# Second attention: source score moved into the Wh product and onto ScalarE, P divided by GpSimd, relu and sum in one VectorE pass, loops unrolled

## The chip, the cores and the metric

The kernel runs on one core of a Trainium2 chip, as one program on five engines: TensorE (PE, with its weight loads PEld), VectorE (DVE), ScalarE (ACT), GpSimd (POOL) and SyncE (SP), which issues the transfers. The metric is the device time of one execution in microseconds.

## The reference

128 graphs of 128 nodes with 128 features each go through four layers, each added to its input: a graph attention (L0), a linear layer, a second graph attention (L1), and a mixture of experts. Each layer begins with a normalisation. The second attention, which the change concerns:

```python
    def _L1_gnn_ref(h, adj, W, a):
        F_out = W.shape[1]
        Wh = jnp.einsum('bnf,fo->bno', h, W)
        src = Wh @ a[:F_out, 0]
        dst = Wh @ a[F_out:, 0]
        e = jax.nn.leaky_relu(src[:, :, None] + dst[:, None, :], negative_slope=0.2)
        scores = jnp.where(adj > 0, e, jnp.float32(NEG_BIG))
        attention = jax.nn.softmax(scores, axis=2)
        h_prime = jnp.einsum('bij,bjo->bio', attention, Wh)
        return jax.nn.relu(h_prime)
    ...
    x = x + _L1_gnn_ref(_layernorm(x, axis=-1), adj, L1_gnn_W, L1_gnn_a)
```

The layer after it needs the mean over the nodes of each graph of the normalised x, from which `route` picks the experts.

## The kernel before

All of x lies in SBUF (`m.X`) from the first layer on, as do the masks (`m.MASK`). The stages `make_weights`, `layer0`, `linear`, `layer1`, `route` and `experts` follow each other, each a block in which every engine has a program of its own; the engines meet through semaphores. The work goes by groups of four graphs (512 columns), 32 groups. Each engine's program is a row of frames, and `f.live(lag)` in frame t handles group t - lag. The order inside a frame is written out by hand and is the order in which that engine works; no scheduler changes it. `run_frames` writes the first and last frames out and loops over the rest, four frames a turn; `run_straight` writes all out. Signs of the scores are turned round, so that the row maximum is a minimum.

In `layer1` group s passes as follows.

- VectorE takes statistics of x for two groups in its even frames (`statistics`, L275) and works out 1/sqrt(var) in 14 small steps (`Rstd.step`, L126 to L143, called `chain`), seven in each frame. Each step waits for the one before. The same 14 steps serve the statistics after the layer (the upper half of the columns), `BEHIND` pairs later, for the means.
- GpSimd makes z (`make_z`, L294). TensorE, frame s: transposes z (L287). ScalarE copies zT (L853).
- TensorE, frame s+1: destination score (L812) and source score (L815) into the same bank, then Wh (L821). ScalarE copies Wh (L884) into `xv`.
- VectorE, frame s+5: four masked minima (L929: score from PSUM plus mask, and the row minimum), one small pass `nmax` (L935), the leaky pass `l_s` (L937).
- ScalarE: exponentials with row sums (L302). TensorE, frame s+3: transposes of P (L287 on `sb_p_s`), ScalarE copies pT (L870), TensorE multiplies with Wh (L830) into one of two banks.
- VectorE, frame s+7: reciprocal of the sums (L917). ScalarE: relu of the product times the reciprocal (L862). VectorE, frame s+8: adds it to X (L945). SP copies the group of X (L775), and TensorE, frame s+8, sums over nodes with 1/sqrt(var) as moving operand (L839) into one bank for all graphs.

So TensorE's frame t stands beside VectorE's frame t+4: both hold the score of group t-1. In VectorE's odd frames the statistics after the layer close the frame, and those of the next two groups open the even frame after it. At the end VectorE waits for all means and copies them (L958); `route` starts from there.

## Time and profile before

| | us |
|---|---|
| median of three runs | 749.12 |
| lowest and highest | 743.87, 749.64 |
| the profiled execution, its own time | 745.15 |
| its span (between the first and the last instruction) | 743.1 |
| TensorE busy | 668.3 (90%) |
| VectorE busy | 612.8 (82%) |
| ScalarE busy | 460.1 (62%) |
| GpSimd busy | 358.3 (48%) |
| second attention, VectorE's first statistics to the copy of the means | 267.8 to 450.3 |

Busy times are the union of an engine's instructions. A stretch of the timeline is laid against the execution's own 745.15. In the timeline an instruction's length includes the part in which the next one already runs; how fast an engine gets on is seen from start to start.

### The profile page before, as it was taken

How to read it: one execution, taken by the hardware profiler on the slowest of the kernel's cores; microseconds unless marked ns; L12 is line 12 of the kernel's file. 1: busy time of each engine (PE TensorE's matmuls, PEld its weight loads, DVE VectorE, ACT ScalarE, POOL GpSimd, SP SyncE). 2: the span in 40 equal slices, each digit the busy share in tenths (PEclk: the TensorE clock that was granted, in tenths of full speed). 3: DMA queues.
4: the chain of work that ended last, by engine and by line, in shares of the span. 5: the costliest groups of instructions: out<-in, count | busy, mean ns of one | idle time of the engine just before them, and what ended most of it. 6: DMA issues, size and time to landing. Idle time of an engine off the chain costs nothing. (4 is left out here: it accounts for less than half of the span.)

```text
span 743.1 us, 20501 instructions
## 1 busy us (share of the span) xinstructions
PE 668.3 (90%) x5305; PEld 621.3 (84%) x5306; DVE 612.8 (82%) x2477; ACT 460.1 (62%) x1287; POOL 358.3 (48%) x644
## 2 busy tenths in 40 slices
PE   4799999999979779999999984899999999989990
PEld 3588989898868767898989883899999998889990
DVE  2888888889689989988888684357999988888998
ACT  0278787787768738877777850335656555555553
POOL 0477777777545444444343101244655555555442
PEclk9899999999999999999999985799999999999995
DMA  6683434220100001212121210333344443334533
GB/s 206 179 241 107 140 110 129 68 84 30 58 1 0 0 29 52 80 71 79 70 85 71 78 72 1 104 101 114 121 142 135 143 126 123 117 113 120 146 87 99
DMA packets 90931, 71.18 MB, mean 96 GB/s; under 512 B 6508, under 2 KB 82038, under 8 KB 90742
## 3 DMA queue, kind: packets, MB, share of 16 engines
q1 hardware_dynamic: 89844, 70.22, 30.5%
q8 instruction: 23, 0.38, 0.2%
q10 hardware_dynamic: 1026, 0.27, 0.2%
q14 instruction: 38, 0.31, 0.2%
HBM read 28.98 MB, written 8.45 MB: 50 GB/s over the span
## 5 line engine op out<-in xcount | busy, mean ns | idle before, releaser
L294 POOL TENSOR_SCALAR sb_z<-sb_X,sb_rstd_both,sb_shift_both 128x128 f32<-128x128 f32 x256 | 122.6, 492 | 125.3 <-DVE sb_shift_both L143 37.0
L1189 PE MATMUL banks<-sb_zT,sb_MASK 128*128 128x128 f32 x1024 | 138.0, 279 | 8.2 <-DVE sb_MASK L1281 8.1
L1263 ACT ACTIVATE sb_uT<-banks 128x512 f32<-128x512 f32 x128 | 76.4, 597 | 99.2 <-PE banks L1189 99.2
L1202 PE MATMUL banks<-sb_w2x,sb_uT 128*128 x1024 | 136.9, 277 | 0.4 <-issue 0.2
L1189 PEld LDWEIGHTS banks<-sb_zT,sb_MASK 128*128 128x128 f32 x1024 | 126.0, 194 | 10.6 <-issue 7.8
L1202 PEld LDWEIGHTS banks<-sb_w2x,sb_uT 128*128 128x128 f32 x1024 | 125.1, 193 | 1.8 <-issue 1.3
L1164 POOL TENSOR_TENSOR sb_xv<-sb_z,sb_e_s 128x512 f32<-128x512 f32 x32 | 41.0, 1282 | 134.2 <-issue 104.9
L302 ACT ACTIVATE sb_p_s<-sb_l_s,sb_nmax 128x128 f32<-128x128 f32 x256 | 100.3, 409 | 4.6 <-DVE sb_l_s L937 3.7
L417 POOL TENSOR_SCALAR sb_h_s<-sb_p_s,sb_rden,sb_nought 128x128 f32<-128x128 f32 x128 | 68.8, 551 | 46.9 <-DVE sb_rden L578 44.4
L294 POOL TENSOR_SCALAR sb_z<-sb_X,sb_rstd,sb_shift 128x128 f32<-128x128 f32 x128 | 58.3, 467 | 30.1 <-DVE sb_shift L143 30.1
L287 PE MATMUL banks<-sb_consts,sb_z 128*128 128x128 f32 x384 | 60.5, 281 | 9.6 <-POOL sb_z L294 7.5
L1243 ACT ACTIVATE sb_xv<-sb_MASK,sb_shift,sb_rstd 128x128 f32<-128x128 f32 x128 | 57.9, 484 | 12.4 <-DVE sb_shift L143 12.4
L1325 DVE SCALAR_TENSOR_TENSOR sb_t_s<-banks,sb_weight,sb_xv 128x128 f32<-128x128 f32 x128 | 43.9, 343 | 25.4 <-PE banks L1202 24.4
L1281 DVE COPY sb_MASK<-sb_w1x 128x256 f32 x132 | 49.8, 440 | 15.1 <-issue 10.3
L287 PEld LDWEIGHTS banks<-sb_consts,sb_z 128*128 128x128 f32 x384 | 47.0, 150 | 11.0 <-POOL sb_z L294 5.5
L553 DVE CUSTOM_DVE_ANT_0 sb_t_s<-banks,sb_mask 128x128 f32<-128x128 f32 x128 | 34.6, 283 | 22.7 <-PE banks L456 18.7
L302 ACT ACTIVATION_READ_ACCUMULATOR sb_p_s<-sb_l_s,sb_nmax 128x1 f32 x256 | 52.5, 205 | 0.0
L319 DVE BATCH_NORM_STATS2 sb_all_stats<-sb_X 128x6 f32<-128x256 f32 (+1 forms) x128 | 51.1, 417 | 0.6 <-PEq L155 0.5
L467 PE MATMUL banks<-sb_xv,sb_pT 128*128 128x128 f32 x256 | 49.5, 275 | 0.0
L929 DVE CUSTOM_DVE_ANT_0 sb_t_s<-banks,sb_mask 128x128 f32<-128x128 f32 x128 | 36.4, 284 | 15.4 <-PE banks L815 13.1
L275 DVE BATCH_NORM_STATS2 sb_stats_both<-sb_X 128x6 f32 (+1 forms) x128 | 44.6, 421 | 3.0 <-DVE sb_shift_both L143 1.1
L815 PEld LDWEIGHTS banks<-sb_src_w,sb_zT 128*128 128x128 f32 x256 | 33.8, 193 | 15.8 <-issue 15.8
(208 smaller groups left out, 1602.2 us busy)
## 6 DMA issues: line engine op xcount, KB each, us to landing
sb_MASK<-sb_w1x SPq DMA_DIRECT2D x124, 128.0 KB, 2.0
sb_X<-in_x SPq DMA_DIRECT2D x32, 256.0 KB, 3.4
sb_adj_in<-in_adj SPq DMA_DIRECT2D x32, 256.0 KB, 3.5
sb_x_copy<-sb_X SPq DMA_DIRECT2D x32, 256.0 KB, 2.3
sb_e_s<-d_b SPq DMA_DIRECT2D x32, 256.0 KB, 3.4
out_x<-sb_adj_in SPq DMA_DIRECT2D x32, 256.0 KB, 2.3
sb_MASK<-sb_mask SPq DMA_DIRECT2D x32, 128.0 KB, 3.1
sb_mask<-sb_MASK SPq DMA_DIRECT2D x32, 128.0 KB, 2.0
```

Source lines behind the costliest of these rows:

```text
L275: v.bn_stats(stats[:, GRP * u + j:GRP * u + j + 2, :].rearrange("p a b -> p (a b)"), x[:, bass.ds(first + j * D, 2 * D)].rearrange("p (g d ...
L287: i = pe.transpose(to[:, j * D:(j + 1) * D], of[:, j * D:(j + 1) * D], ident)
L294: i = pool.tensor_scalar(z[:, j * D:(j + 1) * D], m.X[:, bass.ds(s * W + j * D, D)], rstd[:, j:j + 1], shift[:, j:j + 1], ALU.mult, ALU.add)
L302: i = act.activation(m.p_s[:, q, j * D:(j + 1) * D], m.l_s[:, q, j * D:(j + 1) * D], ACT.Exp, bias=m.nmax[:, q, j:j + 1], scale=-1.0, accu ...
L319: v.bn_stats(m.all_stats[:, bass.ds(s * GRP + j, 2), :].rearrange("p a b -> p (a b)"), m.X[:, bass.ds(s * W + j * D, 2 * D)].rearrange("p ...
L417: i = pool.tensor_scalar(p_norm[:, q, c], m.p_s[:, q, c], m.rden[:, q, j:j + 1], m.nought[:, :], ALU.mult, ALU.add)
L467: i = pe.matmul(bk[:, H_B + q, c], m.pT[:, q, c], m.xv[:, k, j, D:2 * D], start=False, stop=True)
L1189: i = pe.matmul(bk[:, H_B + j % 2, n * P:(n + 1) * P], m.w1_top[:, q, TOPK * j + n // CH, (n % CH) * P:(n % CH + 1) * P], m.zT[:, q, j * D ...
L1202: i = pe.matmul(bk[:, Y_B + j, n * D:(n + 1) * D], m.g_s[:, j % 2, (n * CH + c) * P:(n * CH + c + 1) * P], w2[:, bass.ds(e[n] + c * D, D)] ...
L1243: act.activation(m.f_s[:, k, c], m.o_s[:, k, c], ACT.Identity, bias=m.shift[:, r, GRP * odd + j:GRP * odd + j + 1], scale=m.rstd[:, r, GRP ...
L1263: act.activation(m.g_s[:, j % 2, :], bk[:, H_B + j % 2, :], ACT.Gelu).then_inc(g_ready, 1)
L1281: i = v.tensor_copy(m.w1_top[:, q, n, :], w1[:, bass.ds(e[n], FF)])
```

## The change

Only `layer1`, its weights and `BEHIND` change.

- The source score is no longer four products of its own. Its weight column is the 129th column of `wc`, so Wh and source score come from one product (L820), over two banks. ScalarE copies both to `xv` (L864) and then adds the source score, as its bias operand, to the destination score while it moves that from PSUM to `t_s` (L872). VectorE's masked minima (L928) read `t_s` in SBUF. They wait for ScalarE (`t_ready`) in place of TensorE (`s_done`).
- GpSimd multiplies P with the reciprocal of its sums (L790) before the transposes of P, which move from TensorE's lag 3 to lag 4, and the product with them. The relu on ScalarE goes.
- The product has one bank (`O_B` 7) in place of two. VectorE reads it in one pass, maximum with 0 and sum with X (L905), first in its frame, at lag 9.
- The means read X itself (L838) at lag 10; the copies of X on SP's queue go. `BEHIND` is 6.
- All engines' loops of this stage are written out. In ScalarE's frame the copy of Wh and the additions now come before the exponentials.

On VectorE, at the end of an odd frame and the start of the even one after it, in the steady stretch; before:

```order
L935 SCALAR_TENSOR_TENSOR sb_nmax<-sb_nmin 128x4 [waits b_p_ready,b_s_read]
L937 SCALAR_TENSOR_TENSOR sb_l_s<-sb_t_s 128x512
L141 TENSOR_TENSOR sb_rt_both<-sb_stats_both,sb_rstd_both 128x16 [waits b_rstd_done]
L945 TENSOR_TENSOR sb_X<-sb_X,sb_h_s 128x512 [waits b_h_done]
L143 TENSOR_SCALAR sb_shift_both<-sb_rt_both 128x16 [waits b_rstd_done]
L275 BN_STATS sb_stats_both<-sb_X 128x6 [waits b_x_done,b_rstd_done]
L275 BN_STATS sb_stats_both<-sb_X 128x6 x3
L275 BN_STATS sb_stats_both<-sb_X 128x6 [waits b_rstd_done]
L275 BN_STATS sb_stats_both<-sb_X 128x6 x3
L917 RECIPROCAL sb_rden<-sb_sums 128x4 [waits b_stats_done,b_stats3_done,b_h_done,b_p_ready]
L126 TENSOR_SCALAR sb_var_both<-sb_stats_both 128x16
L929 ISA sb_t_s,sb_nmin<-banks,sb_mask 128x128 [waits b_mask_in1,b_s_done,b_l_ready]
```

The same place after:

```order
L934 SCALAR_TENSOR_TENSOR sb_nmax<-sb_nmin 128x4 [waits b_p_ready,b_s_read]
L936 SCALAR_TENSOR_TENSOR sb_l_s<-sb_t_s 128x512
L141 TENSOR_TENSOR sb_rt_both<-sb_stats_both,sb_rstd_both 128x16 [waits b_rstd_done]
L143 TENSOR_SCALAR sb_shift_both<-sb_rt_both 128x16 [waits b_rstd_done]
L275 BN_STATS sb_stats_both<-sb_X 128x6 [waits b_rstd_done,b_x_done]
L275 BN_STATS sb_stats_both<-sb_X 128x6 x3
L905 SCALAR_TENSOR_TENSOR sb_X<-banks,sb_X 128x512 [waits b_o_done]
L911 RECIPROCAL sb_rden<-sb_sums 128x4 [waits b_pn_ready,b_p_ready]
L275 BN_STATS sb_stats_both<-sb_X 128x6 [waits b_rstd_done]
L275 BN_STATS sb_stats_both<-sb_X 128x6 x3
L126 TENSOR_SCALAR sb_var_both<-sb_stats_both 128x16 [waits b_stats3_done,b_stats_done]
L928 ISA sb_t_s,sb_nmin<-sb_t_s,sb_mask 128x128 [waits b_mask_in1,b_t_ready]
```

The pass on X moved from between the chain's last steps to between the two sets of statistics, and the reciprocal with it; the minima wait for ScalarE.

On TensorE, one frame of the steady stretch after the change (in the frame before, L815 stood behind L812, and L830 waited for `b_h_done`, two groups back):

```order
L287 MATMUL banks<-sb_consts,sb_z 128x128 [waits b_zT_copied,b_z_ready]
L287 MATMUL banks<-sb_consts,sb_z 128x128 x3
L287 MATMUL banks<-sb_consts,sb_h_s 128x128 [waits b_pT_copied,b_pn_ready]
L287 MATMUL banks<-sb_consts,sb_h_s 128x128 x3
L816 MATMUL banks<-sb_zT,sb_dst_w 128x512 [waits b_t_ready,b_zT_copied]
L820 MATMUL banks<-sb_wc,sb_zT 128x129 [waits b_wh_copied]
L820 MATMUL banks<-sb_wc,sb_zT 128x129 x3
L830 MATMUL banks<-sb_xv,sb_pT 128x128 [waits b_x_done,b_pT_copied]
L830 MATMUL banks<-sb_xv,sb_pT 128x128 x3
L838 MATMUL banks<-sb_rstd_both,sb_X 128x1 [waits b_x_done,b_rstd_done]
```

The product L830 now waits for VectorE's pass on the group just before.

The core of the diff:

```diff
-            mark(v.tensor_copy(m.wc[:, :], bank(5, D)))
+            mark(v.tensor_copy(m.wc[:, 0:D], bank(5, D)))
...
-            mark(v.tensor_copy(m.src_w[:, :], bank(2, D)))
+            mark(v.tensor_copy(m.wc[:, D:D + 1], bank(2, D)[:, 0:1]))
...
-BEHIND = 5
+BEHIND = 6
...
-        T_B, PT_B, WH_B, S_B, MEAN_B, O_B = 0, 1, 2, 3, 5, 6
+        T_B, PT_B, WH_B, S_B, MEAN_B, O_B = 0, 1, 2, 4, 6, 7
+        MEAN, O = bk[:, MEAN_B, 0:GRAPHS], bk[:, O_B, :]
+        wh_src = bk[:, WH_B:WH_B + 2, 0:2 * (D + 1)].rearrange("p b (j n) -> p b j n", j=2)
...
-                if f.live(8):
-                    s, k = f.group(8), f.slot(8, 4)
-                    sp.wait_ge(x_done, s + 1)
-                    hold(sp, m)
-                    if f.past(8, 4):
-                        sp.wait_ge(mean_done, s - 3)
-                    sp.dma_start(m.x_copy[:, k, :], grp(m.X, s)).then_inc(x_copied[k], 16)
...
+                if f.live(4):
+                    s, q = f.group(4), f.slot(4, 2)
+                    pool.wait_ge(rden_done, s + 1)
+                    if f.past(4, 2):
+                        pool.wait_ge(pt_done, s - 1)
+                    for j in range(GRP):
+                        c = slice(j * D, (j + 1) * D)
+                        i = pool.tensor_scalar(p_norm[:, q, c], m.p_s[:, q, c], m.rden[:, q, j:j + 1],
+                                               m.nought[:, :], ALU.mult, ALU.add)
+                    i.then_inc(pn_ready, 1)
...
-                if f.live(3):
-                    s, q = f.group(3), f.slot(3, 2)
-                    pe.wait_ge(p_ready, s + 1)
-                    if f.past(3, 1):
+                if f.live(4):
+                    s, q = f.group(4), f.slot(4, 2)
+                    pe.wait_ge(pn_ready, s + 1)
+                    if f.past(4, 1):
                         pe.wait_ge(pT_copied, s)
-                    transpose_graphs(pe, bk[:, PT_B, :], m.p_s[:, q, :], m.ident, pt_done)
+                    transpose_graphs(pe, bk[:, PT_B, :], p_norm[:, q, :], m.ident, pt_done)
                 if f.live(1):
                     s, q = f.group(1), f.slot(1, 2)
                     pe.wait_ge(zT_copied, s + 1)
                     if f.past(1, 2):
-                        pe.wait_ge(s_read, GRP * (s - 1))
-                    pe.matmul(bk[:, S_B + q, :], m.dst_w[:, :], m.zT[:, q, :], start=True, stop=False)
-                    for j in range(GRP):
-                        c = slice(j * D, (j + 1) * D)
-                        i = pe.matmul(bk[:, S_B + q, c], m.zT[:, q, c], m.src_w[:, :], start=False, stop=j == GRP - 1)
-                    i.then_inc(s_done, 1)
+                        pe.wait_ge(t_ready, s - 1)
+                    pe.matmul(bk[:, S_B + q, :], m.dst_w[:, :], m.zT[:, q, :], start=True, stop=True).then_inc(s_done, 1)
                     if f.past(1, 1):
                         pe.wait_ge(wh_copied, s)
                     for j in range(GRP):
-                        c = slice(j * D, (j + 1) * D)
-                        i = pe.matmul(bk[:, WH_B, c], m.zT[:, q, c], m.wc[:, :], start=True, stop=True)
+                        i = pe.matmul(wh_src[:, j // 2, j % 2, :], m.zT[:, q, j * D:(j + 1) * D], m.wc[:, :],
+                                      start=True, stop=True)
                     i.then_inc(wh_done, 1)
-                if f.live(3):
-                    s, q, k = f.group(3), f.slot(3, 2), f.slot(3, 4)
+                if f.live(4):
+                    s, q, k = f.group(4), f.slot(4, 2), f.slot(4, 4)
                     pe.wait_ge(pT_copied, s + 1)
-                    if f.past(3, 2):
-                        pe.wait_ge(h_done, s - 1)
+                    if f.past(4, 1):
+                        pe.wait_ge(x_done, s)
                     for j in range(GRP):
                         c = slice(j * D, (j + 1) * D)
-                        i = pe.matmul(bk[:, O_B + q, c], m.pT[:, q, c], m.xv[:, k, j, D:2 * D],
-                                      start=True, stop=True)
+                        i = pe.matmul(O[:, c], m.pT[:, q, c], m.xv[:, k, j, D:2 * D], start=True, stop=True)
                     i.then_inc(o_done, 1)
-                if f.live(8):
-                    s, k = f.group(8), f.slot(8, 4)
-                    pe.wait_ge(x_copied[k], 16 * (f.it - 1))
-                    p = f.pair(8 + f.k % 2)
+                if f.live(10):
+                    s = f.group(10)
+                    p = f.pair(10 + f.k % 2)
                     pe.wait_ge(rstd_done, (p + BEHIND + 1) * Rstd.STEPS)
+                    pe.wait_ge(x_done, s + 1)
                     for j in range(GRP):
-                        i = pe.matmul(bk[:, MEAN_B, bass.ds(s * GRP + j, 1)], m.x_copy[:, k, j * D:(j + 1) * D],
+                        i = pe.matmul(MEAN[:, bass.ds(s * GRP + j, 1)], m.X[:, bass.ds(s * W + j * D, D)],
                                       before_and_after(both.rstd, p, 1, GRP * (f.k % 2) + j, 1), start=True, stop=True)
                     i.then_inc(mean_done, 1)
 
-            run_frames(pe, step, 8, 1)
+            run_straight(step, 10)
...
-                    act.wait_ge(o_done, s + 1)
-                    act.wait_ge(rden_done, s + 1)
+                    act.wait_ge(pt_done, s + 1)
                     if f.past(4, 2):
-                        act.wait_ge(x_done, s - 1)
-                    for j in range(GRP):
-                        c = slice(j * D, (j + 1) * D)
-                        i = act.activation(m.h_s[:, q, c], bk[:, O_B + q, c], ACT.Relu,
-                                           scale=m.rden[:, q, j:j + 1])
-                    i.then_inc(h_done, 1)
-                if f.live(3):
-                    s, q = f.group(3), f.slot(3, 2)
-                    act.wait_ge(pt_done, s + 1)
-                    if f.past(3, 2):
                         act.wait_ge(o_done, s - 1)
                     act.copy(m.pT[:, q, :], bk[:, PT_B, :]).then_inc(pT_copied, 1)
-                if f.live(2):
-                    s, q = f.group(2), f.slot(2, 2)
-                    act.wait_ge(l_ready, s + 1)
-                    if f.past(2, 2):
-                        act.wait_ge(pt_done, s - 1)
-                    if f.past(2, 2):
-                        act.wait_ge(rden_done, s - 1)
-                    softmax_rows(act, m, q, p_ready, m.sums)
                 if f.live(1):
                     s, k = f.group(1), f.slot(1, 4)
                     act.wait_ge(wh_done, s + 1)
                     if f.past(1, 4):
                         act.wait_ge(o_done, s - 3)
-                    act.copy(m.xv[:, k, :, D:2 * D], by_graph(bk[:, WH_B, :])).then_inc(wh_copied, 1)
-
-            run_frames(act, step, 4, 4)
+                    act.copy(m.xv[:, k, :, D:].rearrange("p (b j) n -> p b j n", b=2), wh_src).then_inc(wh_copied, 1)
+                if f.live(1):
+                    s, q, k = f.group(1), f.slot(1, 2), f.slot(1, 4)
+                    act.wait_ge(wh_copied, s + 1)
+                    if f.past(1, 2):
+                        act.wait_ge(l_ready, s - 1)
+                    for j in range(GRP):
+                        c = slice(j * D, (j + 1) * D)
+                        i = act.activation(m.t_s[:, q, c], bk[:, S_B + q, c], ACT.Identity, bias=m.xv[:, k, j, 2 * D:])
+                    i.then_inc(t_ready, 1)
+                if f.live(2):
+                    s, q = f.group(2), f.slot(2, 2)
+                    act.wait_ge(l_ready, s + 1)
+                    if f.past(2, 2):
+                        act.wait_ge(pn_ready, s - 1)
+                    for j in range(GRP):
+                        c = slice(j * D, (j + 1) * D)
+                        i = act.activation(m.p_s[:, q, c], m.l_s[:, q, c], ACT.Exp,
+                                           bias=m.nmax[:, q, j:j + 1], scale=-1.0, accum_out=m.sums[:, q, j:j + 1])
+                    i.then_inc(p_ready, 1)
+
+            run_straight(step, 4)
...
+                if f.live(9):
+                    s = f.group(9)
+                    v.wait_ge(o_done, s + 1)
+                    v.scalar_tensor_tensor(grp(m.X, s), O, 0.0, grp(m.X, s), ALU.max, ALU.add).then_inc(x_done, 1)
+                if f.live(7):
+                    s, q = f.group(7), f.slot(7, 2)
+                    v.wait_ge(p_ready, s + 1)
+                    if f.past(7, 2):
+                        v.wait_ge(pn_ready, s - 1)
+                    v.reciprocal(m.rden[:, q, :], m.sums[:, q, :]).then_inc(rden_done, 1)
                 if f.k % 2 == 0 and f.live(0) and f.past(0, 2):
                     p = f.pair()
                     v.wait_ge(rstd_done, p * Rstd.STEPS)
@@ -908,25 +917,15 @@
                     v.wait_ge(stats_done, 4 * (p + 1))
                 if f.k % 2 == 0 and f.live(2 * BEHIND):
                     v.wait_ge(stats3_done, 4 * (f.pair(2 * BEHIND) + 1))
-                    hold(v, m)
-                if f.live(7):
-                    s, q = f.group(7), f.slot(7, 2)
-                    v.wait_ge(p_ready, s + 1)
-                    if f.past(7, 2):
-                        v.wait_ge(h_done, s - 1)
-                    v.reciprocal(m.rden[:, q, :], m.sums[:, q, :]).then_inc(rden_done, 1)
                 first = 7 * (f.k % 2)
                 chain(first)
                 if f.live(5):
                     s, q, k = f.group(5), f.slot(5, 2), f.slot(5, 4)
-                    v.wait_ge(s_done, s + 1)
-                    if f.past(5, 2):
-                        v.wait_ge(l_ready, s - 1)
-                    v.wait_ge(mask_in[k], 16 * (f.it - (f.k == 0)))
-                    hold(v, m)
+                    v.wait_ge(t_ready, s + 1)
+                    v.wait_ge(mask_in[k], 16 * (s // 4 + 1))
                     for j in range(GRP):
                         c = slice(j * D, (j + 1) * D)
-                        v.tensor_tensor_reduce(m.t_s[:, q, c], bk[:, S_B + q, c], m.mask[:, k, c], 1.0, 3.0e38,
+                        v.tensor_tensor_reduce(m.t_s[:, q, c], m.t_s[:, q, c], m.mask[:, k, c], 1.0, 3.0e38,
                                                ALU.add, ALU.min, m.nmin[:, q, j:j + 1]).then_inc(s_read, 1)
                         chain(first + 1 + j)
                     v.wait_ge(s_read, GRP * (s + 1))
@@ -936,26 +935,19 @@
                      .then_inc(max_ready, 1)
                     v.scalar_tensor_tensor(m.l_s[:, q, :], m.t_s[:, q, :], SLOPE, m.t_s[:, q, :], ALU.mult, ALU.min)\
                      .then_inc(l_ready, 1)
+                    chain(first + 5, first + 6)
                 else:
-                    chain(*range(first + 1, first + 5))
-                chain(first + 5)
-                if f.live(8):
-                    s, q = f.group(8), f.slot(8, 2)
-                    v.wait_ge(h_done, s + 1)
-                    v.tensor_tensor(grp(m.X, s), grp(m.X, s), m.h_s[:, q, :], ALU.add).then_inc(x_done, 1)
-                chain(first + 6)
-
+                    chain(*range(first + 1, first + 7))
                 if f.k % 2 and f.live(2 * BEHIND - 1):
                     p = f.pair(2 * BEHIND - 1)
                     v.wait_ge(x_done, 2 * (p + 1))
                     v.wait_ge(rstd_done, (p + BEHIND) * Rstd.STEPS)
-                    hold(v, m)
                     for u in range(2):
                         statistics(v, both.stats, m.X, f.group(2 * BEHIND - 1) * W + u * W, 2 + u, stats3_done)
 
-            run_frames(v, step, 2 * BEHIND + 1, 4)
+            run_straight(step, 2 * BEHIND + 1)
```

## Rows read from the trace of the kernel before

**Rows 1.** Busy time of each engine in the steady stretch, granted clock, DMA share.

```profile
311.20:426.80 115.60, 115.60 (x925) 105.10 (x925) 95.91 (x503) 90.48 (x333) 41.64 (x80) 1.00 0.22 79
```

**Rows 2.** Timeline of TensorE, one frame: start, length, what, count.

```profile
371.14 0.64 PE L287 MATMUL banks<-sb_consts,sb_z 128*128 128x128 f32 x4
371.62 0.60 PE L287 MATMUL banks<-sb_consts,sb_p_s 128*128 128x128 f32 x4
372.05 1.02 PE L812 MATMUL banks<-sb_zT,sb_dst_w 128*128 128x512 f32 x2
372.92 1.05 PE L815 MATMUL banks<-sb_src_w,sb_zT 128*128 128x128 f32 x8
373.81 1.06 PE L821 MATMUL banks<-sb_wc,sb_zT 128*128 128x128 f32 x8
374.70 1.06 PE L830 MATMUL banks<-sb_xv,sb_pT 128*128 128x128 f32 x8
375.59 0.95 PE L839 MATMUL banks<-sb_rstd_both,sb_x_copy 128*128 x8
376.40 0.64 PE L287 MATMUL banks<-sb_consts,sb_z 128*128 128x128 f32 x4
```

**Rows 3.** Timeline of VectorE, odd frame and start of the even one.

```profile
374.25 0.29 DVE L929 CUSTOM_DVE_ANT_0 sb_t_s<-banks,sb_mask 128x128 f32<-128x128 f32 x1 [0.77 <-PE banks L815]
...
375.56 0.16 DVE L935 SCALAR_TENSOR_TENSOR sb_nmax<-sb_nmin 128x4 f32<-128x4 f32 x1
...
376.25 0.17 DVE L141 TENSOR_TENSOR sb_rt_both<-sb_stats_both,sb_rstd_both 128x16 f32<-128x16 f32 x1
376.33 0.68 DVE L945 TENSOR_TENSOR sb_X<-sb_X,sb_h_s 128x512 f32 x1
376.93 0.17 DVE L143 TENSOR_SCALAR sb_shift_both<-sb_rt_both 128x16 f32 x1
377.25 2.76 DVE L275 BATCH_NORM_STATS2 sb_stats_both<-sb_X 128x6 f32 x8
380.32 0.18 DVE L917 RECIPROCAL sb_rden<-sb_sums 128x4 f32<-128x4 f32 x1 [0.31 <-DVE sb_stats_both L275]
```

**Rows 4.** Timeline of ScalarE, the same frame.

```profile
371.82 0.58 ACT L853 COPY sb_zT<-banks 128x512 f32<-128x512 f32 x1 [1.08 <-PE banks L287]
372.30 1.15 ACT L862 ACTIVATE sb_h_s<-banks,sb_rden 128x128 f32<-128x128 f32 x4
...
375.32 0.60 ACT L884 COPY sb_xv<-banks 128x512 f32<-128x512 f32 x1
```

**Rows 5.** Timeline of GpSimd: division in the first attention, then z in the second.

```profile
147.23 2.24 POOL L417 TENSOR_SCALAR sb_h_s<-sb_p_s,sb_rden,sb_nought 128x128 f32<-128x128 f32 x4 [1.54 <-DVE sb_rden L578]
...
371.96 2.56 POOL L294 TENSOR_SCALAR sb_z<-sb_X,sb_rstd_both,sb_shift_both 128x128 f32<-128x128 f32 x4 [3.52 <-PE banks L287]
377.22 1.73 POOL L294 TENSOR_SCALAR sb_z<-sb_X,sb_rstd_both,sb_shift_both 128x128 f32<-128x128 f32 x4 [2.71 <-DVE sb_shift_both L143]
```

**Rows 6.** Timeline of VectorE in the first attention.

```profile
147.05 0.66 DVE L583 SCALAR_TENSOR_TENSOR sb_e_s<-sb_e_s,banks 128x512 f32<-128x512 f32 x1
...
149.56 0.29 DVE L553 CUSTOM_DVE_ANT_0 sb_t_s<-banks,sb_mask 128x128 f32<-128x128 f32 x1 [0.43 <-PE banks L456]
...
150.07 0.27 DVE L139 SCALAR_TENSOR_TENSOR sb_ra<-sb_rt,sb_seed 128x16 f32<-128x16 f32 x1
...
151.13 0.15 DVE L559 SCALAR_TENSOR_TENSOR sb_nmax<-sb_nmin 128x4 f32<-128x4 f32 x1
```

**Rows 7.** Timeline of VectorE, the first masked minimum of the second attention.

```profile
277.32 0.29 DVE L929 CUSTOM_DVE_ANT_0 sb_t_s<-banks,sb_mask 128x128 f32<-128x128 f32 x1
```

**Rows 8.** Timeline of VectorE at the stage's end.

```profile
433.16 0.68 DVE L937 SCALAR_TENSOR_TENSOR sb_l_s<-sb_t_s 128x512 f32<-128x512 f32 x1
...
443.78 0.17 DVE L126 TENSOR_SCALAR sb_var_both<-sb_stats_both 128x8 f32<-128x8 f32 x1
...
446.40 0.17 DVE L143 TENSOR_SCALAR sb_shift_both<-sb_rt_both 128x8 f32<-128x8 f32 x1
```

45 lines of the change are left out of this document (22 added, 23 removed).

## The prediction

> **What bounds the kernel now.** I read the page's engine totals and slices first (the table ahead), then the busy times of the second attention's steady stretch, then its timeline engine by engine. The stretch from 311.2 to 426.8 us is 11 pairs of frames, 10.51 us each, and in it TensorE is busy for all 115.6 us at full clock, VectorE for 95.9, ScalarE for 90.5, GpSimd for 41.6 [rows 1]. So the stage runs at TensorE's own pace. One frame of TensorE [rows 2] is, from start to start: transposes of z 0.48, of P 0.43, destination score 0.87, source score 0.89, Wh 0.89, attention times Wh 0.89, node means 0.81; sum 5.26. The others have slack: ScalarE waits about 1.1 us a frame for the z transposes [rows 4], VectorE 0.77 us a pair for the scores [rows 3]. This slack is small, and it is what the change lives on.
>
> **TensorE's part.** The source score's four products go (0.89 us), and Wh gets 129 columns in place of 128 (under 1%, I count nothing). 4.37 us a frame are left, 8.74 a pair. Were TensorE still the bound, 11 pairs would give back 11 x 1.77 = 19.5 us. The question is who is next.
>
> **Totals of the others.** ScalarE loses the relu pass (1.15 us for four) and gains four additions of the same form (one column as operand, 128x128 from PSUM): no change, 8.2 us a pair. GpSimd gets four divisions a frame, in the first attention 2.24 us [rows 5], beside 1.73 to 2.56 for z [rows 5]: 4.0 to 4.8 a frame, at most 9.6 a pair. VectorE keeps the number of its passes; relu-and-add reads PSUM, and the like pass of the first attention took 0.66 [rows 6] against 0.68 for the addition it replaces [rows 3]. In order, with its waits for its own results, it needs 10.51 less the 0.77 of waiting: 9.75 a pair. By totals VectorE would bound, at 9.75.
>
> **The order closes a loop, and that decides.** The product of attention and Wh had two banks and a relu on ScalarE behind it; now it has one bank, and TensorE may write it for group g only when VectorE's pass on group g-1 has read it (the wait for x_done ahead of L830). That pass stands first in VectorE's next frame, so behind all of the frame before: the score of group g+2, made by TensorE one frame earlier. And that score now needs Wh, its copy, and the additions on ScalarE. In every second frame four passes of statistics (L275) stand between too. While TensorE waits at the product, the means, both transposes, the next scores and the next Wh are queued behind it. The loop comes back after two frames. Its length, each from start to start unless said:
>
> ScalarE: handover 0.04 (transposes end at 371.78, the copy starts at 371.82 [rows 2, 4]), copy of Wh 0.60 to its end [rows 4], 0.04, four additions 1.15 to their end (by the relu rows [rows 4]): 1.83. Before, the score went to VectorE without this.
> VectorE: handover 0.04; four masked minima 1.31 (374.25 to 375.56), the small minimum and the leaky pass 0.69 (to 376.25), steps 12 and 13 of the rstd chain, the second waiting for the first, and the wait of the statistics for it 0.53 (0.17, 0.04, 0.17, 0.15), four statistics 1.35 (half of eight in 2.76, less the overlap), relu-and-add 0.67 [rows 3, 6]: 4.59.
> TensorE: handover 0.04; product 0.89, means 0.81, transposes 0.48 and 0.43, destination score 0.87, Wh to its end 1.06 [rows 2]: 4.58.
> Sum: 11.00 us a pair. In the frames without statistics it is some 1.5 less and doesn't count, though VectorE's other statistics use that room.
>
> **GpSimd beside VectorE.** In the rows above GpSimd was mostly idle; after the change it works 8 to 9.6 us a pair. What that does: in the first attention, with GpSimd on z, a chain step between the minima takes 0.27 in place of 0.17, and four minima 1.57 (149.56 to 151.13) in place of 1.31 [rows 3, 6]. I let the two steps 12 and 13 lose 0.13 each as well: +0.5, so **11.5 a pair**. The minima themselves now read both operands from SBUF, where the score came from PSUM; no row shows that beside a busy GpSimd. Bounds: no loss at all (GpSimd waits instead, as at 371.96 where four z took 2.56 in place of 1.73 [rows 5]) gives 11.0; a wait of one GpSimd instruction (0.43) for each of four minima gives 11.5 + 1.7 = 13.2. I take 11.5, since in the nearest rows the minima kept their length (0.29 [rows 6]) and GpSimd's frame has gaps.
>
> The Trainium skill (SBUF — State Buffer, Who interferes with whom) says that a VectorE instruction with two SBUF inputs contends with a GpSimd instruction that reads SBUF, and the later one blocks fully, while one with a single SBUF input does not. It speaks against moving the score to SBUF, and for the relu-and-add, which loses its second SBUF input. By it the time would be that of rival D. The chain steps of rows 6 against those of rows 3 agree; for the minima no row here shows it.
> The same skill (VectorE: DVE Perf Modes, The TRN2 errata) charges a VectorE instruction 62 cycles more from PSUM than from SBUF, an estimate of 0.065 us at 0.96 GHz. By that the loop would gain 4 x 0.065 at the minima and lose 0.065 at relu-and-add: 0.2 a pair, 2 us in all, in the change's favour. The rows don't agree: the 512-wide passes from PSUM and SBUF take 0.66 and 0.68 [rows 3, 6].
>
> **Division.** P's transposes in TensorE's frame wait for GpSimd, which waits for the reciprocal behind relu-and-add. That is 0.1 for the reciprocal, 0.1 until GpSimd starts and 1.8 to 2.24 for four [rows 5], against product, means and z transposes, 2.18 on TensorE: a tie, up to 0.25 a pair more. It costs nothing in the 11.5.
>
> **Fill.** The first P passes one more station (2.24) and the first score another (1.83), before the loop settles: +4.0 once; 2 if half hides behind the rstd chain that bounds the start (the first minimum is at 277.32 [rows 7]), 6 if the loop already holds in the short frames before the means begin.
> **Tail.** BEHIND 6 puts one more pair of frames behind the last score. After it VectorE has little but chain steps 0.20 apart (14 from 443.78 to 446.40 [rows 8]) and sets of four statistics at 1.35; 14 steps and a set are 4.2, and I add 0.3 for the later last score: +4.5, bounds 3 to 6, for the means and the whole routing wait for this.
> **Covers.** The copies of X (256 KB each) leave SP's queue; nobody waited for them, the means ran without a gap [rows 2]: 0. The unrolled loops: 0 on TensorE, which shows no gap at the loop's branch; the removed hold instructions and register work are at most the 0.31 us before the reciprocal [rows 3], inside VectorE's slack. The weights' stage swaps a copy of 128 columns for one of 1: 0. Source-score copies and x_copied semaphores go the same way.
>
> **Sum.** 11 x (11.5 - 10.51) = 10.9; fill 4.0; tail 4.5: +19.4 us on the profiled execution's 745.15, so 764.6. The median of the three runs is 4 above that execution; I set **766**, halfway between the two. Low end of this case: 11 x 0.49 + 2 + 3 = 10.4, 755.5; high end 11 x 2.69 + 6 + 6 = 41.6, 786.7.
>
> **Rivals.**
> A. VectorE bounds instead: its frames drift so that relu-and-add comes early enough and the loop never closes. 11 x (9.75 - 10.51) = -8.4, fill and tail +8.5: 745. For it: the totals above. Against it: the order of VectorE's rows fixes that pass behind the previous frame's minima. Chance 0.13.
> B. The other side, faster: VectorE hides even its own waits, now that loop registers and holds are gone, and runs at its busy time of 8.72 a pair [rows 1], while ScalarE finishes the additions before VectorE comes to them. It decides from the point where TensorE never waits for x_done: 11 x (8.74 - 10.51) + 8.5 = -11: 734; low fill and tail, 731. Against it: VectorE's wait for its own statistics, 0.31 in a pair [rows 3], stays, and so does the place of x_done in TensorE's order. Chance 0.07.
> C. The loop holds and GpSimd costs it nothing: 11 x 0.49 + 8.5 = 13.9 or, with the low fill and tail, 10.4: 755 to 759. Chance 0.2, half of it within 1% of the median.
> D. Each minimum in the loop waits for a GpSimd instruction: 13.2 a pair, 745.15 + 11 x 2.69 + 8.5 = 783. It is the rule of the Trainium skill's SBUF page above, as a mechanism of these rows: 1.7 a pair. For it: z took 2.56 where VectorE ran two-input passes [rows 5], so the two do block each other. Against it: in that case GpSimd waited, not VectorE. Chance 0.12.
> The forecast, 759 to 778, gets 0.48.
>
> **Numbers.** A measurement of this kernel tells some 1% (7.5 us) from no change. Faster by more than 1% is B, 0.07. Within 1%: A and half of C, 0.23. Slower: the rest, 0.70. The range takes in A down to 742 (its fill and tail at 5.5) and D's near half up to 784; left out are B and D's far half, some 0.15.
>
> **What would show it.** TensorE with waits before L830, released by VectorE's pass on X (L905), some 2.8 us a pair; a pair of frames 11.5 apart in L287's rows; VectorE idle before L928 on ScalarE's additions (L872) in the frames with odd number only; GpSimd busy 8 us a pair or more; minima with starts 0.40 apart; the last rstd step 4 to 5 us later behind the last leaky pass than the 12.7 of before. The forecast is wrong if TensorE waits at P's transposes for GpSimd (the division would be the loop), or if it shows no wait at L830.

## The result: slower by twice what was forecast

The changed kernel takes **781.58 us** (median, 777.02 to 783.09) against 749.38 (743.87 to 750.10) of the kernel before on the same chip: ratio 1.0535, 95% interval 1.0468 to 1.0602. The ratios, here and below, compare fast runs alone (a run more than 1.5% above the fastest of its kernel is left out), so they differ from the quotient of the medians, which is 1.043 here. Slower, as forecast, but by 32 us in place of 17, and by 5.4% where 766 over 749.12 is 2.3%. The profiled execution took 783.09, 37.9 more than the 745.15 of before, and it is this difference that is taken apart here.

One kind of row carries it: the leaky pass, one a group, in VectorE's timeline (128x512, `sb_l_s<-sb_t_s`). Before, group 8's starts at 313.39, group 31's at 433.16, and the copy of the node sums at 450.30; now 320.24, 457.45 and 484.93. So:

- up to group 8: +6.85 (1.26 of it is there when the stage begins, 267.84 against 269.10, where nothing changed; 5.6 is the fill);
- group 8 to group 31, 11.5 pairs of frames: 119.77 before, 137.21 now, **+17.4**;
- from there to the copy: 17.14 before, 27.48 now, **+10.3**;
- behind the stage: 294.85 before, 298.16 now, +3.3, in code that did not change.

Busy time of each engine in 11 pairs of the steady stretch and in the tail (the columns are those of [rows 1]):

```profile
core 0: us, PE busy (x) PEld busy (x) DVE busy (x) ACT busy (x) POOL busy (x), PEclk, DMA share, GB/s
318.45:451.35 132.90, 109.70 (x747) 93.22 (x746) 99.06 (x498) 94.54 (x331) 90.61 (x174) 0.92 0.06 21
451.35:484.93 33.58, 28.29 (x140) 26.28 (x139) 21.97 (x107) 8.81 (x35) 6.22 (x12) 0.61 0.00 0
```

Where [rows 1] had TensorE busy for all of 115.6 us at full clock, it now works 110 of 133 us, VectorE 99 and GpSimd 91 (8.2 a pair, the forecast said 8 or more): no engine is full. And TensorE's granted clock is 0.92, in the tail 0.61. TensorE through two pairs, beside [rows 2] (columns: start, duration, then the group and the wait ahead of it):

```profile
start us, us, engine line op out<-in xcount [idle before <-releaser]
383.99 1.13 PE L830 MATMUL banks<-sb_xv,sb_pT 128*128 128x128 f32 x8 [2.10 <-DVE sb_X L905]
...
386.24 0.60 PE L287 MATMUL banks<-sb_consts,sb_h_s 128*128 128x128 f32 x4
386.68 1.02 PE L816 MATMUL banks<-sb_zT,sb_dst_w 128*128 128x512 f32 x2
...
388.83 1.13 PE L830 MATMUL banks<-sb_xv,sb_pT 128*128 128x128 f32 x8 [0.23 <-DVE sb_X L905]
...
395.14 1.13 PE L830 MATMUL banks<-sb_xv,sb_pT 128*128 128x128 f32 x8 [1.72 <-DVE sb_X L905]
...
396.92 0.81 PE L287 MATMUL banks<-sb_consts,sb_z 128*128 128x128 f32 x4
397.52 1.06 PE L287 MATMUL banks<-sb_consts,sb_h_s 128*128 128x128 f32 x4
398.38 1.92 PE L816 MATMUL banks<-sb_zT,sb_dst_w 128*128 128x512 f32 x2
400.08 1.34 PE L820 MATMUL banks<-sb_wc,sb_zT 128*128 128x129 f32 x8
401.26 1.06 PE L830 MATMUL banks<-sb_xv,sb_pT 128*128 128x128 f32 x8
...
407.88 0.35 PE L830 MATMUL banks<-sb_xv,sb_pT 128*128 128x128 f32 x1 [2.10 <-DVE sb_X L905]
```

The first thing to see is the wait before L830, released by VectorE's pass on X (L905): 2.10 us, 0.23, 1.72, and none at 401.26, for the pass was long done by then. The second is what follows the third of them: P's transposes take 1.06 in place of 0.60 (397.52), the destination score 1.92 in place of 1.02 (398.38). The granted clock is 0.50 there, from about 397.3 to 400.7 us: TensorE works at 1.2 GHz in place of 2.4. This comes back every second pair. From pass to pass of L905 in the odd frames it is 11.15 us (383.17 to 394.32), then 12.74 (to 407.06), then 11.14 (to 418.20), then 12.74 (to 430.94).

VectorE in the pair at full clock, beside [rows 3]:

```profile
388.00 0.68 DVE L905 SCALAR_TENSOR_TENSOR sb_X<-banks,sb_X 128x512 f32<-128x512 f32 x1
...
390.43 0.32 DVE L928 CUSTOM_DVE_ANT_0 sb_t_s<-sb_t_s,sb_mask 128x128 f32<-128x128 f32 x1 [1.60 <-ACT sb_t_s L872]
...
391.90 0.68 DVE L936 SCALAR_TENSOR_TENSOR sb_l_s<-sb_t_s 128x512 f32<-128x512 f32 x1
392.51 0.16 DVE L141 TENSOR_TENSOR sb_rt_both<-sb_stats_both,sb_rstd_both 128x16 f32<-128x16 f32 x1
...
392.98 1.42 DVE L275 BATCH_NORM_STATS2 sb_stats_both<-sb_X 128x6 f32<-128x256 f32 x4
394.32 0.68 DVE L905 SCALAR_TENSOR_TENSOR sb_X<-banks,sb_X 128x512 f32<-128x512 f32 x1
394.91 0.17 DVE L911 RECIPROCAL sb_rden<-sb_sums 128x4 f32<-128x4 f32 x1
```

Its first minimum waits 1.60 us for ScalarE's additions (L872). Then the leaky pass, steps 12 and 13, four statistics (1.42), and only then the pass on X that TensorE waits for, and the reciprocal that GpSimd waits for. ScalarE and GpSimd beside them ([rows 4, 5] before): the copy of Wh, the additions, and the divisions.

```profile
388.63 0.59 ACT L864 COPY sb_xv<-banks 128x516 f32<-128x516 f32 x1 [1.11 <-PE banks L820]
389.25 1.14 ACT L872 ACTIVATE sb_t_s<-banks,sb_xv 128x128 f32<-128x128 f32 x4
```

```profile
384.03 1.91 POOL L790 TENSOR_SCALAR sb_h_s<-sb_p_s,sb_rden,sb_nought 128x128 f32<-128x128 f32 x4 [4.43 <-DVE sb_rden L911]
...
388.86 1.75 POOL L790 TENSOR_SCALAR sb_h_s<-sb_p_s,sb_rden,sb_nought 128x128 f32<-128x128 f32 x4 [0.40 <-DVE sb_rden L911]
```

The tail on VectorE ([rows 8] before) and on TensorE:

```profile
457.45 0.69 DVE L936 SCALAR_TENSOR_TENSOR sb_l_s<-sb_t_s 128x512 f32<-128x512 f32 x1
...
462.77 0.69 DVE L905 SCALAR_TENSOR_TENSOR sb_X<-banks,sb_X 128x512 f32<-128x512 f32 x1 [0.60 <-PE banks L830]
...
467.98 0.69 DVE L905 SCALAR_TENSOR_TENSOR sb_X<-banks,sb_X 128x512 f32<-128x512 f32 x1 [3.00 <-PE banks L830]
...
473.19 0.69 DVE L905 SCALAR_TENSOR_TENSOR sb_X<-banks,sb_X 128x512 f32<-128x512 f32 x1 [1.71 <-PE banks L830]
...
476.40 0.17 DVE L143 TENSOR_SCALAR sb_shift_both<-sb_rt_both 128x8 f32<-128x8 f32 x1
...
480.76 0.17 DVE L143 TENSOR_SCALAR sb_shift_both<-sb_rt_both 128x8 f32<-128x8 f32 x1
484.93 0.29 DVE L950 COPY sb_node_sums<-banks 128x128 f32<-128x128 f32 x1 [3.99 <-PE banks L838]
```

```profile
465.87 2.08 PE L830 MATMUL banks<-sb_xv,sb_pT 128*128 128x128 f32 x8 [0.68 <-ACT sb_pT L858]
...
471.07 2.08 PE L830 MATMUL banks<-sb_xv,sb_pT 128*128 128x128 f32 x8 [0.68 <-ACT sb_pT L858]
472.94 11.95 PE L838 MATMUL banks<-sb_rstd_both,sb_X 128*128 128x1 f32 x56
```

VectorE waits 0.60, 3.00 and 1.71 us for products; a product takes 2.08 us here and a frame of TensorE 5.2 (465.87 to 471.07), all at the half level. Part of that is not new. In the kernel before, TensorE is at the half level from about 441.4 us on, and its last 16 products of the means take twice what 16 took a little earlier:

```profile
439.25 1.84 PE L839 MATMUL banks<-sb_rstd_both,sb_x_copy 128*128 128x1 f32 x16
...
446.71 3.55 PE L839 MATMUL banks<-sb_rstd_both,sb_x_copy 128*128 128x1 f32 x16 [0.94 <-DVE sb_shift_both L143]
```

### The profile page after: what moved, and what is told of

Read it like the earlier page. It is cut to its first block and busy times, and to the rows that moved or that the text cites. A ratio compares the mean times of both kernels' runs of the same rounds, so it can differ in the third digit from the quotient of the medians.

```text
span 781.3 us, 19463 instructions
## 1 busy us (share of the span) xinstructions
PE 668.6 (86%) x5049; PEld 612.0 (78%) x5050; DVE 623.3 (80%) x2491; ACT 465.6 (60%) x1287; POOL 428.4 (55%) x772
## 5 line engine op out<-in xcount | busy, mean ns | idle before, releaser
L294 POOL TENSOR_SCALAR sb_z<-sb_X,sb_rstd_both,sb_shift_both 128x128 f32<-128x128 f32 x256 | 129.7, 520 | 33.6 <-POOLq L737 20.4
L1181 PE MATMUL banks<-sb_zT,sb_MASK 128*128 128x128 f32 x1024 | 138.1, 279 | 10.6 <-DVE sb_MASK L1273 10.4
L417 POOL TENSOR_SCALAR sb_h_s<-sb_p_s,sb_rden,sb_nought 128x128 f32<-128x128 f32 x128 | 69.2, 555 | 45.6 <-DVE sb_rden L578 43.1
L790 POOL TENSOR_SCALAR sb_h_s<-sb_p_s,sb_rden,sb_nought 128x128 f32<-128x128 f32 x128 | 61.8, 497 | 59.2 <-DVE sb_rden L911 59.2
L287 PE MATMUL banks<-sb_consts,sb_z 128*128 128x128 f32 x384 | 62.2, 287 | 12.1 <-POOL sb_z L294 8.1
L928 DVE CUSTOM_DVE_ANT_0 sb_t_s<-sb_t_s,sb_mask 128x128 f32<-128x128 f32 x128 | 39.5, 309 | 40.4 <-ACT sb_t_s L872 40.4
L1273 DVE COPY sb_MASK<-sb_w1x 128x256 f32 x132 | 54.8, 478 | 14.9 <-issue 9.5
L830 PE MATMUL banks<-sb_xv,sb_pT 128*128 128x128 f32 x256 | 38.4, 296 | 30.8 <-DVE sb_X L905 28.8
L830 PEld LDWEIGHTS banks<-sb_xv,sb_pT 128*128 128x128 f32 x256 | 33.5, 204 | 35.3 <-issue 30.6
L287 PEld LDWEIGHTS banks<-sb_consts,sb_z 128*128 128x128 f32 x384 | 47.6, 151 | 13.9 <-POOL sb_z L294 7.4
L553 DVE CUSTOM_DVE_ANT_0 sb_t_s<-banks,sb_mask 128x128 f32<-128x128 f32 x128 | 34.7, 283 | 23.2 <-PE banks L456 18.7
L820 PEld LDWEIGHTS banks<-sb_wc,sb_zT 128*128 128x128 f32 x256 | 37.1, 208 | 19.5 <-issue 19.2
L302 ACT ACTIVATE sb_p_s<-sb_l_s,sb_nmax 128x128 f32<-128x128 f32 x128 | 49.7, 393 | 1.1 <-DVE sb_l_s L561 1.1
```

The source lines that it names most:

```text
L287: i = pe.transpose(to[:, j * D:(j + 1) * D], of[:, j * D:(j + 1) * D], ident)
L294: i = pool.tensor_scalar(z[:, j * D:(j + 1) * D], m.X[:, bass.ds(s * W + j * D, D)], rstd[:, j:j + 1], shift[:, j:j + 1], ALU.mult, ALU.add)
L417: i = pool.tensor_scalar(p_norm[:, q, c], m.p_s[:, q, c], m.rden[:, q, j:j + 1], m.nought[:, :], ALU.mult, ALU.add)
L790: i = pool.tensor_scalar(p_norm[:, q, c], m.p_s[:, q, c], m.rden[:, q, j:j + 1], m.nought[:, :], ALU.mult, ALU.add)
L830: i = pe.matmul(O[:, c], m.pT[:, q, c], m.xv[:, k, j, D:2 * D], start=True, stop=True)
L1181: i = pe.matmul(bk[:, H_B + j % 2, n * P:(n + 1) * P], m.w1_top[:, q, TOPK * j + n // CH, (n % CH) * P:(n % CH + 1) * P], m.zT[:, q, j * D ...
```

## The experiments

Two questions: is the loop of 11 us what sets the pair, and through what does it run; and is the rest, the long pairs and the tail, TensorE's clock. The ratios are to runs of the kernel before on the same chip: the median of all of these was 748.22 beside runs 1, 2, 3 and 5, 743.88 beside 4, 6, 7 and 8, and 746.94 beside 9 to 11. Single times of one kernel differ by 1 to 2% (the kernel before ran from 736 to 753 us), so the verdicts rest on rows of the stage wherever they can. Each edited kernel has its own line numbers behind the edit.

**1. Two banks again.** In the changed kernel the product gets two banks, the score one.
```diff
-                    if f.past(4, 1):
-                        pe.wait_ge(x_done, s)
+                    if f.past(4, 2):
+                        pe.wait_ge(x_done, s - 1)
-                        i = pe.matmul(O[:, c], m.pT[:, q, c], m.xv[:, k, j, D:2 * D], start=True, stop=True)
+                        i = pe.matmul(O[q][:, c], m.pT[:, q, c], m.xv[:, k, j, D:2 * D], start=True, stop=True)
```


> The changed kernel, with two banks for the product of attention and Wh again (the score gets one bank instead), so that the product of group g waits only for the pass on X of group g-2. Theory 1 (the order through the single bank closes a loop of 11.15 us a pair of frames, and TensorE's waits in it let its clock fall, which makes every second pair 12.7): both go. The pair comes to VectorE's own pace, 9.8 to 10.3 us, TensorE waits less than 1 us a pair before L830, and the granted clock stays above 0.97 in the stage. 11 x (12.06 - 10.1) = 22 us less, and 3 to 6 less in the tail: 752 to 758. Theory 2 (the score on ScalarE and the division on GpSimd are what lengthens a frame, the bank only shows it): the pair stays above 11.5 and the time above 772. Theory 3 (the unrolled code costs it): above 772 too, with idle time that nothing releases.


Measured: 780.54 (779.62 to 781.87), ratio 1.0577 [1.0503, 1.0650]: **nothing gained**. Theory 2's figures came out (a mean pair of 11.9, above 772), theory 1 fell. The wait before L830 is gone, and another stands on TensorE, before P's transposes (L287 on sb_h_s), for GpSimd's division (L790):

```profile
382.27 0.66 PE L287 MATMUL banks<-sb_consts,sb_h_s 128*128 128x128 f32 x4 [1.88 <-POOL sb_h_s L790]
...
393.40 0.89 PE L287 MATMUL banks<-sb_consts,sb_h_s 128*128 128x128 f32 x4 [1.89 <-POOL sb_h_s L790]
394.08 1.92 PE L816 MATMUL banks<-sb_zT,sb_dst_w 128*128 128x512 f32 x2
```

The pair at full clock is 11.13 us (382.27 to 393.40), the others are 12.5 to 12.7, and the granted clock falls behind the second of these waits: the score at 394.08 takes 1.92. The score's single bank is not what holds it: TensorE waits for the additions before L816 only in the fill (1.50 us at 279.69, 1.51 at 283.62), not in these pairs. The reciprocal stands right behind the pass on X in VectorE's order, so reciprocal, division and P's transposes close a second loop of the same length; runs 2, 7 and 9 test that. The forecast had seen this path ("a tie") and counted it at nothing. That was right as a sum, but it hid that the bank alone could not be the remedy.

**2. The pass on X ahead of the statistics,** still with one bank.
```diff
-                if f.live(9):
-                    s = f.group(9)
-                    v.wait_ge(o_done, s + 1)
-                    v.scalar_tensor_tensor(grp(m.X, s), O, 0.0, grp(m.X, s), ALU.max, ALU.add).then_inc(x_done, 1)
...
+                if f.live(8):
+                    s = f.group(8)
+                    v.wait_ge(o_done, s + 1)
+                    v.scalar_tensor_tensor(grp(m.X, s), O, 0.0, grp(m.X, s), ALU.max, ALU.add).then_inc(x_done, 1)
                 if f.k % 2 and f.live(2 * BEHIND - 1):
                     p = f.pair(2 * BEHIND - 1)
```


> The changed kernel, with its one bank, but VectorE's pass on X stands behind the leaky pass and ahead of the statistics of the odd frames, not first in the next frame. Nothing is taken away, only moved. Theory 1: the chain steps (0.53 us) and the four statistics (1.35) leave the loop, so it is 9.3 us a pair at full clock and VectorE's own work of some 9.8 to 10.3 sets the pace: 752 to 762, TensorE's waits before L830 under 1 us a pair, clock above 0.95. Theory 2 (GpSimd or ScalarE set the pair): no change within 1%, 774 to 789. Theory 3 (the single bank is the cause, wherever the pass stands): TensorE goes on waiting some 2 us before L830 in a pair, above 772.


Measured: 770.20 (769.04 to 773.95), ratio 1.0433 [1.0365, 1.0501]; 11 us less than the changed kernel. The pair at full clock falls only to 10.94 (6.15 + 4.79 between passes), because the second loop stays: TensorE waits for the division, and GpSimd for the reciprocal, which still stands behind four statistics (386.99 to 388.32). The time is in none of the three expected ranges.

```profile
388.58 1.90 POOL L790 TENSOR_SCALAR sb_h_s<-sb_p_s,sb_rden,sb_nought 128x128 f32<-128x128 f32 x4 [1.71 <-DVE sb_rden L907]
```

```profile
390.54 0.66 PE L287 MATMUL banks<-sb_consts,sb_h_s 128*128 128x128 f32 x4 [0.91 <-POOL sb_h_s L790]
...
401.48 0.65 PE L287 MATMUL banks<-sb_consts,sb_h_s 128*128 128x128 f32 x4 [0.92 <-POOL sb_h_s L790]
```

But its waits are now below 1 us each, and the clock stays at 1.00 from 300 to 416 us: there are no long pairs up to there (behind 416 us two of 12.78 follow). Most of the 11 us gained are the long pairs that are gone.

**3 and 4. Fillers in the wait.** Products of 256 columns that nothing reads, in TensorE's even frames ahead of the wait for the pass on X; ten in the first run, four in the second.
```diff
+                    for _ in range(WARM if f.k % 2 == 0 else 0):
+                        pe.matmul(bk[:, MEAN_B, 2 * D:4 * D], m.ident, m.w12[:, :], start=True, stop=True)
                     pe.wait_ge(pT_copied, s + 1)
```


> The changed kernel, with ten filler products of 256 columns each in TensorE's even frames ahead of its wait for the pass on X; they write columns that nothing reads. They are 1.07 us at full clock, inside a wait of 2.10. Theory 1 (the loop is 11.15 us, and what is above it is TensorE's clock falling because TensorE waits): the clock stays near 1.00 in 300 to 455 us, no pair of 12.7 is left, 11 x 0.9 = 10 us less and up to 5 less in the tail: 766 to 772. Theory 2 (every second pair is long for a reason of its own, and the clock only follows): the pairs of 12.7 stay, and the time is 781 or more. Theory 3 (the clock falls by how much TensorE works, not how it waits): a lower clock and above 785.

> The changed kernel with four filler products of 256 columns in TensorE's even frames ahead of its wait for the pass on X, where the run with ten had fillers of 0.45 us each, 4.48 us together and longer than the wait. Four are 1.79 us, inside the wait of 2.10. Nothing else of the loop changes. Theory 1 (the loop is 11.15 us at full clock; the pairs of 12.7 are TensorE's clock falling in the waits): granted clock 1.00 in 310 to 450 us, every pair within 0.2 of 11.15, so 11 x 0.9 = 10 us less, and 0 to 5 less in the tail: 767 to 773. Theory 2 (the long pairs have a cause of their own and the clock follows them): pairs of 12.7 remain, 778 or more.


Ten: 786.28 (783.99 to 798.62), ratio 1.0639 [1.0512, 1.0766]. The expectation had sized them at 0.107 us each; they take 0.45 (twenty passes of 0.22 in 4.48), longer than the wait, and the pair became 13.05, though with the clock at 1.00 (theory 3 had the time, above 785, but with a lower clock). Four: **769.58** (760.91 to 771.88), ratio 1.0374 [1.0254, 1.0495]. Nothing was taken out of the loop and 1.9 us of work a pair put into TensorE:

```profile
318.00:440.00 122.00, 118.21 (x820) 100.19 (x821) 99.56 (x498) 93.50 (x330) 95.14 (x174) 1.00 0.07 23
```

```profile
379.91 1.13 PE L835 MATMUL banks<-sb_xv,sb_pT 128*128 128x128 f32 x8
...
389.16 1.89 PE L829 MATMUL banks<-sb_w,sb_consts 128*128 128x256 f32 x8
391.02 1.13 PE L835 MATMUL banks<-sb_xv,sb_pT 128*128 128x128 f32 x8
```

TensorE is now busy 97% of the time, and between 323 and 424 us every pair is 11.11 to 11.14 (379.91 to 391.02). From group 8's leaky pass to group 31's it is 127.98 us (321.03 to 449.01), against 137.21 without and 119.77 before. So of the 17.4 us of the steady stretch **9.2 are the clock and 8.2 are the loop**. The long pairs have no cause of their own: with the clock at 1.00 they are gone.

**5. No division.** GpSimd makes z alone; P is transposed as ScalarE left it, behind the same reciprocal, so the kernel leaves out the division of the attention's rows by their sums.
```diff
-                    for j in range(GRP):
-                        c = slice(j * D, (j + 1) * D)
-                        i = pool.tensor_scalar(p_norm[:, q, c], m.p_s[:, q, c], m.rden[:, q, j:j + 1],
-                                               m.nought[:, :], ALU.mult, ALU.add)
...
-                    transpose_graphs(pe, bk[:, PT_B, :], p_norm[:, q, :], m.ident, pt_done)
+                    transpose_graphs(pe, bk[:, PT_B, :], m.p_s[:, q, :], m.ident, pt_done)
```


> The changed kernel without GpSimd's division: P is transposed as ScalarE left it, behind the same reciprocal, so the attention's rows are not normalised (this part of the computation is left out). GpSimd then only makes z, some 60 us less work in the stage. Theory 1 (GpSimd is not in the loop): the pair at full clock falls from 11.15 to 11.0 at most, the waits before L830 stay at 2 us, the clock still falls every second pair; with 2 to 3 us less in fill and tail, 774 to 780. Theory 2 (VectorE's minima wait for GpSimd's instructions): the minima's block of the even frames falls from 1.63 to below 1.40 and the pair by 1 us or more: 760 to 770. Theory 3 (P's transposes waiting for GpSimd set the loop): below 765.


Measured: 775.87 (765.29 to 777.57), ratio 1.0467 [1.0260, 1.0675]. The pair, taken where the clock is 1.00, is 10.99 (6.44 + 4.55), 0.16 below 11.15, with waits of 1.8 to 2.0 us before the product and long pairs (12.7) as before. So the loop through the single bank holds with GpSimd idle most of the time. Four minima with their chain steps take 1.22 us without GpSimd beside them (390.09 to 391.31) and 1.63 with (385.40 to 387.03, in the changed kernel), but the 0.4 is in the frame where VectorE has time; in the odd frame, the one in the loop, it is 1.22 against 1.40 (390.43 to 391.83).

**6. The unrolled loops alone,** in the kernel before.
```diff
-            run_frames(pe, step, 8, 1)
+            run_straight(step, 8)
```


> The kernel before with nothing but its four loops of the second attention unrolled. Theory 1 (the changed kernel's loss is in waits between engines): the time stays within 1% of before, 742 to 752, and a pair of frames stays at 10.45 to 10.5 us. Rival (the longer unrolled code itself costs time, by instructions that come late): a pair of 10.8 or more with idle time that nothing releases, above 757.


Measured: 748.04 (745.42 to 751.88), ratio 1.0139 [1.0045, 1.0233] against a set of runs of before that ranges from 736 to 750; in the profiled runs 745.44 against 745.15, and a pair of 10.51 (350.84 to 361.35 in the addition to X). The unrolling costs nothing that the stage shows; from its group 8 to its group 31 it takes 119.44 against 119.77, and to the copy 17.14 in both. By the totals, 0.5 to 2.3% above, a small cost can't be ruled out; the gap of 32 us isn't there.

**7. Pass and reciprocal ahead of the statistics.** Run 2, and the reciprocal (lag 6) moved behind the pass on X too.
```diff
-                if f.live(7):
-                    s, q = f.group(7), f.slot(7, 2)
-                    v.wait_ge(p_ready, s + 1)
...
+                if f.live(6):
+                    s, q = f.group(6), f.slot(6, 2)
+                    v.wait_ge(p_ready, s + 1)
+                    if f.past(6, 2):
+                        v.wait_ge(pn_ready, s - 1)
+                    v.reciprocal(m.rden[:, q, :], m.sums[:, q, :]).then_inc(rden_done, 1)
                 if f.k % 2 and f.live(2 * BEHIND - 1):
```


> The changed kernel with the pass on X and the reciprocal both ahead of the odd frames' statistics on VectorE (the pass on X alone gave a pair of 10.94 us, with TensorE's P transposes waiting 0.9 us for GpSimd's division and that for the reciprocal behind two of the four statistics). Theory 1 (two loops of nearly one length run through VectorE's order, one by the pass on X and the single bank, one by the reciprocal, the division and P's transposes): with both released, the pair falls by 1.1 us or more, to VectorE's own 9.7 to 9.9; 770.2 less 11 to 13: 757 to 760. Theory 2 (GpSimd's own load, z and division, now sets the pair): the pair stays above 10.6 and the time above 766.


Measured: **752.16** (746.68 to 763.43), ratio 1.0122 [1.0015, 1.0229]. The order of two instructions on VectorE takes the ratio from 1.054 to 1.012. The pair is 10.13 us (6.21 + 3.92) where 9.7 to 9.9 was expected, the clock 1.00; group 8 to group 31 takes 116.0 us (318.27 to 434.27), 3.8 less than before the change. TensorE waits once a pair:

```profile
325.00:405.00 80.00, 71.21 (x540) 61.88 (x539) 73.26 (x362) 67.45 (x238) 66.19 (x127) 1.00 0.08 28
```

```profile
356.82 1.13 PE L830 MATMUL banks<-sb_xv,sb_pT 128*128 128x128 f32 x8 [1.11 <-DVE sb_X L934]
...
366.95 1.13 PE L830 MATMUL banks<-sb_xv,sb_pT 128*128 128x128 f32 x8 [1.11 <-DVE sb_X L934]
```

**8. The same with BEHIND 5** and the means at lag 8.


> The same as the run with pass and reciprocal ahead of the statistics, and BEHIND back at 5 with the means at lag 8. Theory 1 (the sixth pair of frames costs one set of statistics and fourteen chain steps at the end, 1.42 + 14 x 0.20 = 4.2 us, and the tail's remaining growth is TensorE's half clock, that is its product's frames of 5.2 us): 4 to 5 us less than that run, 752 to 756. Rival (BEHIND 5 brings a new wait, statistics for the pass on X or TensorE's means for the chain, in each pair): no gain or a loss against that run, with waits of TensorE at the means.


Measured: 759.78 (747.51 to 763.00), too scattered for a ratio. From the last leaky pass to the copy it takes 22.21 us (442.92 to 465.13) against 26.95 in run 7: 4.7 less, as expected. But the pair is 10.4 in the second half of the stage and longer in the first (318.92 to 341.65 for two pairs), so the rival is right as well. What lengthens the later pairs wasn't followed up. In the first half the trace shows the clock again: behind waits of 0.59 and 1.59 us before the product (324.94 and 331.14) the destination score takes 1.64 in place of 1.02 (334.87), and the granted clock of 318 to 342 us is 0.93.

**9. Two banks on top of run 7.**


> The run with the pass on X and the reciprocal ahead of the statistics, and the product's two banks back as well. Theory 1 (its pair of 10.13 us is still the loop through the single bank: TensorE waits 1.11 us before L830 for the pass on X): the wait goes, the pair comes to 9.6 to 9.9, 11 x 0.4 = 4 us less: 745 to 750. Theory 2 (10.13 is VectorE's or GpSimd's own length): no change within 1%, pair 10.1.


Measured: 756.63 (744.30 to 760.71), ratio 1.0094 [0.9990, 1.0198]; no gain on run 7 that can be told. The pair is 10.12, again: the wait for the pass on X (1.11) is gone, one for the division (0.94) is there.

```profile
366.34 0.66 PE L287 MATMUL banks<-sb_consts,sb_h_s 128*128 128x128 f32 x4 [0.94 <-POOL sb_h_s L790]
...
376.47 0.66 PE L287 MATMUL banks<-sb_consts,sb_h_s 128*128 128x128 f32 x4 [0.94 <-POOL sb_h_s L790]
```

Theory 1 fell, in the same way as in run 1. Theory 2 has the figures, but not quite the reason: VectorE still waits 0.72 us a pair for the additions, so its own length is 9.4 (10.12 less 0.72), and two loops of one length lie above it again.

**10 and 11. The clock in the tail.** Run 7 and then run 9, with fillers in TensorE's waits behind the last score only.
```diff
+                    if not f.live(1):
+                        fill(pe, 3 if f.live(2) else 1)
                     pe.wait_ge(pT_copied, s + 1)
...
+                    if not f.live(4) and f.k % 2 == 0:
+                        fill(pe, 4)
                     pe.wait_ge(rstd_done, (p + BEHIND + 1) * Rstd.STEPS)
```


> The run with the pass on X and the reciprocal ahead of the statistics, and filler products of 256 columns (0.45 us each at full clock) in TensorE's waits behind the last score only: 3 and twice 1 ahead of the last three products, 4 ahead of every second group of means. Theory 1 (the tail is long because TensorE stands at half clock in it: VectorE waits 5.3 us for its products, and the last means take 3.6): granted clock near 1.00 behind 435 us, from the last leaky pass to the last rstd step some 19 in place of 23.1 us, and 1.7 less in the last means: 5 to 6 us less than that run. Theory 2 (the chain of steps and the sixth pair set the tail at any clock): within 2 us of that run.

> Both edits together: two banks, pass on X and reciprocal ahead of the statistics, fillers in the tail's waits. Theory 1: the gains add, 4 + 5 to 6 us below the run without either: 740 to 745, the first version that is not slower than before (743 to 749). Theory 2: above 750.


In the profile the tail does what was expected. From the last leaky pass to the copy of the node sums, run 7 first, then run 10:

```profile
434.30:461.20 26.90, 23.04 (x104) 22.01 (x104) 16.25 (x71) 3.48 (x13) 3.60 (x8) 0.53 0.00 1
```

```profile
434.60:455.20 20.60, 19.16 (x136) 17.19 (x135) 16.06 (x72) 3.51 (x13) 3.52 (x8) 1.00 0.00 1
```

26.95 us (434.27 to 461.22) become 20.54 (434.60 to 455.14): **6.4 us of the tail of run 7 are the clock**, 4.9 of them ahead of the last rstd step (23.12 against 18.24) and 1.5 in the last means, behind it. Run 11 has 20.55 (431.41 to 451.96) where run 9 has 25.53 (431.29 to 456.82), so 5.0 there. The totals do not show it: 753.29 (752.28 to 755.29), ratio 1.0125 [1.0034, 1.0216], and 752.34 (749.81 to 757.36), ratio 1.0126 [1.0053, 1.0199]. By them theory 2 would stand in both. In the profiled run 10 what lies behind the stage took 300.2 us, in run 7 293.6, with no edit there; whether that is chance or follows from the edit is not shown. No version beats the kernel before; runs 7, 9, 10 and 11 are 0.9 to 1.3% above it, and only for run 9 does the interval reach down to no change.

## Why the prediction was wrong

**What bounds the stage before: right,** as run 7 shows from the other side: with the source score off TensorE and both loops shortened, the pair is 10.13, below the 10.51 of before.

**Totals: right in order, VectorE's 0.3 too large.** In run 7 VectorE waits once a pair (0.72), so its own length is 9.4, not 9.75. GpSimd's 8.2 a pair was inside the forecast 8.0 to 9.6.

**The loop, in mechanism: right.** TensorE waits before L830 for L905, VectorE before L928 for L872, GpSimd fills up. Summed at 11.00 without GpSimd, it measured 10.99 in run 5, in part because small misses cancel. In the changed kernel's pair of 11.15 (383.17 to 394.32) ScalarE's part is 1.80 (1.83 forecast), VectorE's 4.60 (4.59), TensorE's 4.75 (4.58): behind a wait the product starts 0.15 after its release and takes 0.97 in place of 0.89, which the rows of a TensorE that never waits could not show. **Its addition for GpSimd was too large:** 0.5 taken, 0.16 measured (run 5). The chain steps 12 and 13 lose nothing (0.47 from the first to the statistics, 392.51 to 392.98); the loss is in the minima. This made the steady term 10.9 where the loop alone gave 8.2. The Trainium skill (SBUF — State Buffer, Who interferes with whom) speaks of a full block between VectorE instructions with two SBUF inputs and GpSimd's. The trace agrees in part: in the even frame one minimum in four takes 0.47 us in place of 0.28, the other three are untouched, and rival D, its rule made into a pair of 13.2, is refuted, though its 783 us is the time that came out.

**What failed is the step behind all of these: "Sum: 11.00 us a pair" and "+4.5" for the tail were worked out with TensorE's rows at full clock,** those of a stretch in which it never waited. The change makes TensorE wait, and where it waited 2.10, 0.23 and 1.72 us between 381.9 and 395.1, its granted clock fell to the half level for part of the next frame. That is one link of the same loop, so it lengthens every second pair by 1.6: 9.2 us over the stage (run 4). In the tail, TensorE's frames of 5.2 us at half clock are longer than what VectorE has to do beside them. Run 10 against run 7 puts the clock's price there at 6.4 us; 1.5 of these, the slow last means, the kernel before pays too, so 4.9 is what the growth of the tail owes to the clock, carried over from run 7's tail (26.95) to this one (27.48). The forecast priced each wait at its length and gave it no effect on the work that follows. The profile held the sign: where TensorE waits in the kernel before, in the 23.5 us of its tail (426.8 to 450.3, around [rows 8]), its granted clock is 0.81, not 1.00. The Trainium skill says it too, of a kernel with longer waits (TensorE: Matmul & The Clock Gate, HAM oscillation — how this bites in real kernels): a wait that returns in each turn of a loop can throttle the array in each turn. The trace agrees, for every second pair: in the steady stretch slices of 10 us at 0.83 to 0.86 come between slices at 0.97 to 1.00.

**Tail: the term itself right.** One more pair (statistics 1.42 and fourteen steps, 476.40 to 480.76, 4.36), 4.7 by run 8; 4.5 forecast. With 4.9 for the clock that is 9.3 to 9.6, against 10.3 measured; the rest stays open. So the last rstd step came 10 us later behind the last leaky pass, not 4 to 5. **Fill:** 5.6 against 4.0, inside its bounds; TensorE stands at half clock for part of it (0.73 in 286 to 296 us). In run 9, where the clock is 1.00 there, the first pass on X comes 2.8 us earlier than in run 7 (292.68 against 295.47), but its second bank takes out a wait as well, and the clock's share is not shown.

**Division: no cost in the sum, but a second loop of the same length** (runs 1, 2, 7 and 9), so that a repair of one leaves the other. **Unrolling: nothing in the rows of the stage** (run 6). The other covers (the copies of X, the small copies) show no new wait either.

The account of the 18.5 us between the forecast 764.6 and 783.09: clock 9.2 in the stage and 4.9 in the tail, fill 1.6, stage start 1.3, behind the stage 3.3 (the last two in code that did not change), less 2.7 for the steady term at full clock (8.2 in place of 10.9); that is 17.6, and 0.9 stay open. The chances were not at fault so much as their list: no rival had a clock in it, so nothing between 778 and 787 stood for it but D. That 781.58 lies inside the range (up to 784) is owed to D's place in it, and so to luck.

## What to carry to other kernels

When a change makes a full TensorE wait, read the granted clock of stretches where it already waits, and work the loop out once more with those rows; where a wait is inside the loop, the slower clock is on the path too. Before a wait is repaired by a buffer, look at what else the same engine publishes beside the releaser: if two consumers hang on neighbouring instructions, both must move, and moving them ahead of work that nobody waits for is cheaper than a bank.

## What the runs showed of the hardware

- Filler products, 1.9 or 4.5 us a pair, changed nothing in what TensorE's other rows take, and kept its clock at 1.00 (1.00 in 300 to 450 us of run 3 and in 310 to 450 of run 4): with four, the kernel with more work was 11.3 us faster in its profiled run (771.76 against 783.09) than the one without.
- Waits of 0.9, 0.4 and 0.2 us in a pair of 10.94 (run 2), or of 1.11 in one of 10.13 (run 7), left the clock at 1.00. It fell, in every second pair, behind one wait of 1.9 in a pair of 11.13 (run 1) and behind those of 2.10, 0.23 and 1.72 in the changed kernel.
- A product of 128x256 in f32 takes two passes of 0.22 us at full clock (twenty in 4.32 us from start to start, 379.21 to 383.53 in run 3).
- The same unchanged code behind the stage took between 286.6 us (run 3) and 300.2 (run 10) in single profiled executions. A tail shorter by 6 us can drown in that.
